# One chunk in 64 fetched row by row by SyncE instead of gathered by GpSimd

### Which function is being tuned?

```python
# x (3125, 256) f32; src, dst, edge_type_8 (50000,) int32, edges sorted by dst; weight (8, 256, 256)
all_h = jnp.einsum('ni,rio->nro', h, weight)              # h is x
msg = all_h[src, rel]
agg = jax.ops.segment_sum(msg, dst, num_segments=h.shape[0])
mean = jnp.mean(agg, axis=0)
var = jnp.mean(jnp.square(agg - mean), axis=0)
out = (agg - mean) * jax.lax.rsqrt(var + 1e-05) * gamma + beta
x = _layernorm(x + out, axis=-1)
```

### What does the change do?

The 128 rows of the last chunk of every fourth phase (chunks 63, 127, 191, 255 and 319, five of the 391) go into a tile of their own, `single_rows`. SyncE loads their row numbers 16 at a time into registers and issues one DMA of 1 KB for each row. It begins on the rows of one such chunk when TensorE is done with the one before; for the first it begins behind the load of `z`. GpSimd leaves these chunks out. The loops of GpSimd and TensorE over phases become loops over four phases, written out.

```diff
+PERIOD = 4
+PERIODS = PHASES // PERIOD
+LEFT = PHASES - PERIODS * PERIOD
+SP_ROWS, ROW_LOAD = 128, 16
...
+        single_src = sb("single_src", [1, PERIODS, P], I32)
+        single_rows = sb("single_rows", [P, DIM])
...
+        def fetch_rows(eng, kind, j, first, count, done):
+
+            _, sources = nc.values_load_multi_w_load_instructions(
+                single_src[0:1, bass.ds(j, 1), first:first + count].rearrange("a j e -> a (j e)"), engines=(kind,),
+                min_val=0, max_val=NODES - 1, skip_runtime_bounds_check_because="sources are rows of x")
+            for e in range(count):
+                eng.dma_start(single_rows[first + e:first + e + 1, :], x[bass.ds(sources[e], 1), :]).then_inc(done, 16)
...
             sp.dma_start(z[0:LAST_NODES, TILES - 1, :], x[full:NODES, :]).then_inc(x_in, 16)
+
+            sp.wait_ge(single_in, 16)
+            sp.wait_ge(flag_ready, 1)
+            bad = sp.value_load(violations[0:1, 0:1], min_val=0, max_val=1)
+            with sp.If(bad < 1):
+                with sp.Fori(0, PERIODS) as j:
+
+                    sp.wait_ge(multiplied, (j * PERIOD + 1) * PHASE)
+                    for first in range(0, SP_ROWS, ROW_LOAD):
+                        fetch_rows(sp, mybir.EngineType.SP, j, first, ROW_LOAD, sp_fetched)
...
-                with pool.Fori(1, PHASES) as i:
+                def gather_phase(i, fetched=False):
                     for h in range(PARTS):
 
                         pool.wait_ge(stage_loaded[h], i + 1)
                         pool.sem_inc(part_started, 1)
-                        gather_part(h, PART)
+                        gather_part(h, PART - (fetched and h == PARTS - 1))
+
+                for n in range(1, PERIOD):
+                    gather_phase(n, fetched=(n == PERIOD - 1))
+                with pool.Fori(1, PERIODS) as j:
+                    for n in range(PERIOD):
+                        gather_phase(j * PERIOD + n, fetched=(n == PERIOD - 1))
+                for i in range(PERIODS * PERIOD, PHASES):
+                    gather_phase(i)
...
-                def sum_chunk(c, k, phase):
-                    pe.wait_ge(gathered[k], (phase + 1) * 16)
+                def sum_chunk(c, k, gathers, period=None):
+                    if period is None:
+                        pe.wait_ge(gathered[k], gathers * 16)
+                    else:
+                        pe.wait_ge(sp_fetched, (period + 1) * (SP_ROWS * 16))
...
+                with pe.Fori(0, PERIODS) as j:
+                    for n in range(PERIOD - 1):
+                        run_phase(j * PERIOD + n, j * (PERIOD - 1) + n + 1)
+                    run_phase(j * PERIOD + PERIOD - 1, None, period=j)
+                for n in range(LEFT):
+                    run_phase(PERIODS * PERIOD + n, PERIODS * (PERIOD - 1) + n + 1)
```

More of the change, by code:

```diff
@@ L151, in build @@
         first_staged = sem("first_staged")
+        single_in = sem("single_in")
+        sp_fetched = sem("sp_fetched")
         stage_loaded = [sem(f"stage_loaded{h}") for h in range(PARTS)]
@@ L254, in _ @@
                 sp.dma_start(beta_t[:, :], beta.rearrange("(h p) -> p h", p=P)).then_inc(affine_in, 16)
+            period = PERIOD * PHASE * P
+            sp.dma_start(single_src[:, :, :], src[0:PERIODS * period].rearrange(
+                "(a j s) -> a j s", a=1, j=PERIODS)[:, :, period - P:period]).then_inc(single_in, 16)
             full = (TILES - 1) * P
@@ L748, in sum_chunk @@
                     for h in range(HALVES):
-                        last = pe.matmul(sums[:, k % SUM_SLOTS, h * P:(h + 1) * P], rows[:, k, h * P:(h + 1) * P],
+                        half = slice(h * P, (h + 1) * P)
+                        last = pe.matmul(sums[:, k % SUM_SLOTS, half],
+                                         rows[:, k, half] if period is None else single_rows[:, half],
                                          select[:, k % SEL_SLOTS, :, :].rearrange("p r n -> p (r n)"),
@@ L755, in _, with run_phase @@
                 pe.wait_ge(ring_cleared, 2)
-                with pe.Fori(0, PHASES) as i:
+                def run_phase(i, last_slot_gathers, period=None):
                     for k in range(PHASE):
-                        sum_chunk(i * PHASE + k, k, i)
+                        if k < PHASE - 1:
+                            sum_chunk(i * PHASE + k, k, i + 1)
+                        else:
+                            sum_chunk(i * PHASE + k, k, last_slot_gathers, period)
                         if k == FOLD_LAG:
@@ L765, in _ @@
                     c = PHASES * PHASE + k
-                    sum_chunk(c, k % PHASE, PHASES + k // PHASE)
+                    last_slot = k % PHASE == PHASE - 1
+                    sum_chunk(c, k % PHASE, PHASES - PERIODS + 1 if last_slot else PHASES + 1 + k // PHASE)
                     if k == FOLD_LAG:
```

### Where does the old version spend its time?

How to read it: one execution, slowest core, us unless ns; L and a number is a source line. 1 busy time by engine, 2 the same in 40 slices (tenths; PEclk the granted TensorE clock), 3 DMA queues, 4 the chain that set the end, 5 groups by cost and what they waited for, 6 DMA issues and landing times.

```text
span 534.8 us, 12108 instructions
## 1 busy us (share of the span) xinstructions
PE 450.0 (84%) x3338; PEld 412.6 (77%) x3338; DVE 311.3 (58%) x1009; ACT 100.3 (19%) x210; POOL 380.1 (71%) x410
## 2 busy tenths in 40 slices
PE   2888988988988988988988988988988988988873
PEld 1888977887887877877887877877877887978762
DVE  7566665555655555565555555565564555555476
ACT  6022022021022022022022022022021022020155
POOL 6777777777777777777777777777777777777122
PEclk9999899989989999999989999999998989999988
DMA  8495333333333333333333333333333333333006
GB/s 247 119 297 153 102 104 108 104 102 108 104 102 108 105 102 106 107 101 106 108 101 105 107 101 105 108 103 103 108 103 103 108 103 103 109 106 105 7 15 228
DMA packets 29544, 60.48 MB, mean 113 GB/s; under 512 B 7552, under 2 KB 17036, under 8 KB 29532
## 3 DMA queue, kind: packets, MB, share of 16 engines
q0 software_dynamic: 18768, 51.23, 33.1%
q1 hardware_dynamic: 10350, 8.90, 5.2%
q10 hardware_dynamic: 414, 0.20, 0.1%
HBM read 57.10 MB, written 3.20 MB: 113 GB/s over the span
## 4 chain that ended last, share of the span: by engine, by line
POOL 40%; issue 24%; PE 23%; DVE 7%; DVEq 3%; ACT 1%; DMA 1%; POOLq 1%; ACTq 0%
POOL rows L284 40%; PE sums L749 11%; PE proj L718 10%; DVEq L562 2%; DVE ring L540 1%; DVE ln_stats L652 1%; ACT z L442 1%; DMA rows<-in_x,staged 1%; DVE ring L551 1%; DVE ring L553 1%; DVE z L647 1%; DVE select L534 0%; DVEq L551 0%; POOLq L322 0%; PE proj L827 0%
## 5 line engine op out<-in xcount | busy, mean ns | idle before, releaser
L284 POOL DMA_INDIRECT rows<-in_x,staged x391 | 371.1, 949 | 121.0 <-issue 115.4
L749 PE MATMUL sums<-select,rows 128*128 128x128 f32 x1564 | 268.3, 296 | 63.4 <-DVE select L534 31.9
L749 PEld LDWEIGHTS sums<-select,rows 128*128 128x128 f32 x1564 | 214.5, 199 | 97.0 <-issue 49.0
L540 DVE TENSOR_TENSOR ring<-ring,sums 128x256 f32 x391 | 165.0, 422 | 158.3 <-PE sums L749 154.5
L718 PE MATMUL proj<-ring,w_sb 128*128 (+1 forms) x1664 | 251.2, 282 | 0.7 <-DVE ring L553 0.7
L718 PEld LDWEIGHTS proj<-ring,w_sb 128*128 128x128 f32 x1664 | 222.8, 199 | 0.9 <-DVE ring L553 0.9
L534 DVE TENSOR_SCALAR select<-lattice,key 128x128 f32<-128x128 f32 x391 | 120.3, 308 | 9.2 <-DVE ring L553 5.9
L351 ACT ACTIVATE staged<-source 128x4 int32 (+1 forms) x97 | 19.7, 205 | 344.6 <-PE sums L749 344.4
L398 ACT ACTIVATE ring<-zeros 128x2048 f32 x23 | 43.9, 1910 | 0.0
L551 DVE TENSOR_TENSOR ring<-ring (+1 forms) x24 | 10.2, 427 | 39.4 <-issue 39.4
L354 ACT ACTIVATE agg_t<-proj 128x128 f32 (+1 forms) x52 | 14.4, 277 | 69.2 <-PE proj L718 69.2
(11 more groups left out here) (78 smaller groups left out, 71.1 us busy)
## 6 DMA issues: line engine op xcount, KB each, us to landing
rows<-in_x,staged POOLq DMA_INDIRECT x391, 2.8
z<-in_x SPq DMA_DIRECT2D x1, 3072.0 KB
w_sb<-in_L_gnn_weight SPq DMA_DIRECT2D x1, 2048.0 KB
out<-z SPq DMA_DIRECT2D x3, 640.0 KB
out<-z SPq DMA_DIRECT2D x1, 512.0 KB
out<-z SPq DMA_DIRECT2D x1, 384.0 KB
out<-z SPq DMA_DIRECT2D x1, 256.0 KB
src_rows<-in_src ACTq DMA_DIRECT2D x1, 192.0 KB
```

What stands on the lines that cost most here:

```text
L284: pool.indirect_dma_start(out=rows[0:edges, slot, :], out_offset=None, in_=x[:, :], in_offset=bass.IndirectOffsetOnAxis(ap=indices, axis=0 ...
L540: dve.tensor_tensor(ring[:, :, :, bass.ds(at, WINDOW)], ring[:, :, :, bass.ds(at, WINDOW)], sums[:, k % SUM_SLOTS, 0:DIM].rearrange("p (h ...
L749: last = pe.matmul(sums[:, k % SUM_SLOTS, h * P:(h + 1) * P], rows[:, k, h * P:(h + 1) * P], select[:, k % SEL_SLOTS, :, :].rearrange("p r ...
```

### What were the times without the change?

| what | value |
|---|---|
| median of three runs | 535.91 us (533.74 to 536.58) |
| the profiled execution's own time | 536.59 us |
| its span in the trace | 534.8 us |
| GpSimd (POOL) busy | 380.1 us, 71% |
| TensorE (PE) busy | 450.0 us, 84% |
| VectorE (DVE) busy | 311.3 us, 58% |
| ScalarE (ACT) busy | 100.3 us, 19% |
| DMA, mean over the span | 113 GB/s |

### Did it help?

About level: a run takes 0.44% less time than it did.

The changed kernel takes 533.82 us (median of nine runs, 532.87 to 535.23), the kernel before 536.16 us in the same comparison. The ratio is 0.9956, with a 95% interval of 0.9943 to 0.9969: 2.3 us faster, where 5.6 us were forecast (from 535.9 to 530.3 us).

The account below looks back on a forecast made before the run. GpSimd's issuing was taken to bound the chunk loop: 535.9 - 6.3 = 529.6 us, with a us or less for the first period, giving 530.3 us, range 528.6 to 546; faster by over 0.5% 0.58, within 0.5% 0.16, slower 0.26.

Parts of the forecast that it names:

- The bound and the saving: GpSimd's back-to-back gathers bound the chunk loop at 1.25 us each; five fewer save 6.3 us, all reaching the end.
- the first period just fits, and I put a us or less on it: SyncE's first 128 rows end at about 93 us, just before GpSimd stalls at about 94 us; cost a us or less.
- The cost of a row: On SyncE: 0.29 us between issues, at most 0.1 us register load, some 0.06 us address; estimated 0.45 us, 58 us a period.
- 0.5 us a row: Case of slower row issue on SyncE: a loss of some 6 us, which eats the gain.
- 0.6 us a row: Strongest slower case: first period costs GpSimd 18 us, later ones some 3 us each, 560 us; slower overall given 0.26.
- The hand-over: From SyncE's last row to GpSimd's next gather: no term named; SyncE, held until 33 us, ends at about 93 us.
- The deadline: GpSimd's chunk 62 counted back from 488 us to 78 us; 12 more gathers, 15 us, then a stall at about 94 us.
- the forecast wait of TensorE at chunk 63: TensorE waits some 12 us at chunk 63 for SyncE's rows while GpSimd can still gather 12 chunks.
- The later periods: SyncE's periods after the first have 63 x 1.25 = 79 us for 58 us of row issuing, enough.
- The DMA traffic and the loops: The rows' extra DMA traffic replaces as much gather traffic, so no cost; the loops over four phases got no term.

### Why was the prediction wrong?

The prediction said 530.3 us, and the kernel took 533.82 us. The direction was right, the size was not: 2.3 us of the forecast 5.6 us came. The main cause is that GpSimd, whose issuing bounds the loop, was stalled for 3.0 us by the first chunk that SyncE fetched, chunk 63, whose rows came too late.

- **The bound and the saving.** It was said that GpSimd's issuing, 1.25 us a gather, bounds the loop, and that five gathers fewer take 6.3 us off the end. In the main this held. With the first 128 rows issued ahead of the load of `z`, and everything else of the change left, the kernel took 530.66 us against 535.97 us before, 5.3 us off, and its last gather began 5.7 us earlier. With only the last four chunks fetched, the last gather began 5.0 us earlier, four times 1.25 us, and the kernel took 531.44 us.
- **The step that failed: "the first period just fits, and I put a us or less on it".** The mechanism was named, its size was not. GpSimd stalled 3.0 us, before the gather of chunk 76, the first that needs row numbers staged after chunk 63 is multiplied; the rows of chunk 63 landed at 99.2 us. It is shown by putting the first rows earlier, which brought chunk 76 from 101.73 to 98.73 us and the kernel to 530.66 us, and by leaving the first chunk to GpSimd, which made the kernel faster (531.44 us) than fetching it too late (533.82 us). The forecast had 1 us to spare, an end at 93 us against a deadline of 94 us. Measured, the issue ended 7.2 us later than its 33 + 58 = 91 us and the hand-over behind it took 1.6 us more than the 2 us left for it, while the deadline lay 4.7 us later: together 4.1 us worse, so that 1 us to spare became a stall of 3.0 us. The next three points give these terms.
- **The cost of a row.** It was estimated at 0.45 us; SyncE took 64.6 us for the first 128, 0.505 us a row, and ended at 98.2 us. The register load was less than the 0.1 us a value put for it (1.14 us for 16, 0.07 us each). What was too small was the rest: 0.29 us from issue to issue and 0.06 us for the address, which no row stood behind, make 0.35 us, and from row to row it was 0.41 us: 0.225 us of issue, 0.066 us of register operation and move, and 0.12 us of gaps around them. The remaining 0.02 us a row are the first issue, 1.24 us behind the load of `z`, and some longer gaps. The prediction had itself priced 0.5 us a row, at a loss of some 6 us, and did not take that for the likely case; its own terms give 33 + 64 + 2 - 94 = 5 us there. At 0.6 us a row its loss of 3 us in each later period doesn't follow either, as 128 rows then take 77 us of the 79 us.
- **The hand-over.** A late row does not release GpSimd at once. From the end of the last issue to the gather of chunk 76 another 3.6 us passed: the row landed at 99.2 us, TensorE began chunk 63 at 99.41 us, ScalarE staged the next row numbers from 100.72 to 100.92 us, and the gather began at 101.73 us. For all this the prediction had no term but the 2 us, unexplained, from 91 to 93 us. With a hand-over as long as this one, the rows had to land by about 96.2 us, 2.5 us ahead of the gather, to cost nothing.
- **The deadline.** It was put at 94 us, by counting back from a gather at 488 us taken for the last. The last gather began at 492.93 us. GpSimd was due at chunk 76 at 98.7 us, where that gather began once the rows were early. This second error worked against the first: with the deadline at 94 us the loss would have been some 5 us more. For the same reason it is luck that the forecast wait of TensorE at chunk 63, some 12 us, came out at 12.6 us: it was put from 81 to 93 us and lasted from 86.8 to 99.4 us.
- **The later periods.** It was said that they have room. They had: TensorE waited for fetched rows once, in the first period.
- **The DMA traffic and the loops.** The prediction put nothing on either, and the runs agree: with the loops alone the kernel took 535.76 us, with the 640 rows fetched beside all 391 gathers 535.79 us, against 535.97 us. What the change saves is thus 1.25 us of GpSimd's issuing for each chunk. The Trainium skill, "Trainium Kernel Development and Optimization", section "Key Constraints", says that DMAs of SyncE, ScalarE and GpSimd run on the same 16 DMA engines, and that issuing from several engines only saves issue time. On the saving these runs agree, with the 1.25 us a chunk; that the DMA engines are the same ones was not tried.
- **What is left.** Saving and stall make -6.3 + 3.0 = -3.3 us, and the last gather came 2.3 us earlier. About 0.2 us of the difference lies in the five gathers after the stall; the rest is spread over the loop. The last gather came 0.6 us later than before in the two kernels that gather all 391 chunks, 0.5 us later than five gathers fewer give where the first rows went ahead of `z`, and at just the time that four gathers fewer give where four chunks were fetched on time, so a drift of this size is within what one traced run and another differ by. No cause of it was isolated. Nor is the last gather quite the end: the traced spans differ by 3.7 us (534.8 and 531.1 us), as in the kernel before the rows of chunk 387 took 4.28 us to land, against a median of 2.8 us, and TensorE's last projections, which begin behind the chunks, began at 498.98 us against 495.40 us.

### What carries over to other kernels?

When work moves from a bounding engine to an idle one, the rate of the idle engine is not enough: work out when it can start the first time, when the first result is due, and how long the result takes through the engines behind it (here 3.6 us from the end of the last issue to the next gather). Take the due time from the timeline, not from a merged chain. A buffer between two engines (here 12 staged chunks) hides a late result until it runs dry, and then hands the whole rest to the bounding engine, so a few hundredths of a microsecond a row decide it. Putting a load whose result is needed only at the end behind the urgent small ones held GpSimd up nowhere in this kernel, and brought back the 3 us.

### What did the runs show of the hardware?

A DMA of one row at an address from a register costs SyncE 0.225 us to issue and 0.41 us from row to row, with 0.037 us of register operation and 0.029 us of move in it. Sixteen registers load from on-chip memory in 1.14 us. One register took SyncE 0.494 us, in the load of a flag before the first rows of the changed kernel (duration in ns, min/median/max):

```profile
L282 SPq TENSOR_LOAD <-violations x1: 494/494/494, 32.3 to 32.3; - x1
```

The Trainium skill, "DMA: Bandwidth & Descriptors", section "Latency and other measured facts", states a floor of about 600 ns for such a load. The 0.494 us lie below it, and here the measurement decides.

The wait of TensorE also cost it its clock. The windows of the changed kernel (us, busy us and count of TensorE's matmuls, its weight loads, VectorE, ScalarE and GpSimd, then the granted clock, DMA share, GB/s), before the wait, in it, and after it:

```profile
80.00:86.50 6.50, 6.50 (x60) 6.50 (x59) 4.32 (x15) 0.48 (x2) 4.97 (x6) 1.00 0.36 104
86.50:99.40 12.90, 0.28 (x3) 0.11 (x2) 0.74 (x2) 0.00 (x0) 9.19 (x10) 0.63 0.37 108
99.40:102.00 2.60, 2.59 (x12) 2.60 (x13) 0.42 (x1) 0.20 (x1) 0.27 (x1) 0.50 0.10 38
102.00:106.00 4.00, 3.37 (x24) 3.08 (x24) 2.73 (x9) 2.20 (x3) 3.08 (x4) 0.81 0.23 67
106.00:112.00 6.00, 6.00 (x56) 6.00 (x55) 4.21 (x16) 0.64 (x3) 4.42 (x6) 1.00 0.38 113
```

TensorE was at the full 2.4 GHz until it ran dry; when the rows came it worked at 0.50, 1.2 GHz, for at least 2.6 us, and was back at full clock in the stretch from 106 us. The four matmuls of chunk 63 took 1.20 us, where four of a chunk took 0.61 us just before the wait. As GpSimd stood still until they were done, I estimate from these two that the lower clock made 0.6 of the 3.0 us; it was not tried apart.
